# Attention maxima 28 units ahead, split after the turn, with four reciprocals in three batches

**Trace summary.** The page is one execution under the profiler, slowest core; times in us unless marked ns, Lnnn a source line. Parts: engine busy times, 40 slices in busy tenths (PEclk is TensorE's granted clock), DMA queues, the critical chain, the costliest instruction groups (busy, mean ns, idle before and its releaser), DMA issues. The chain is left out here.

```text
span 5019.9 us, 88346 instructions
## 1 busy us (share of the span) xinstructions
PE 4703.0 (94%) x30164; PEld 3627.2 (72%) x30165; DVE 3009.2 (60%) x5707; ACT 2266.4 (45%) x4559; POOL 2377.1 (47%) x1835
## 2 busy tenths in 40 slices
PE   6999996999999999999999699999899999999999
PEld 5788885655555555555556478888799987689999
DVE  6222227788888988898884622222555548665444
ACT  4222224466666666666663422222443435444443
POOL 1545424288888888888883044533411107420000
PEclk8999997899999999999999899999999999999999
DMA  7223228477778777877775723322533212151110
GB/s 224 78 88 104 90 73 293 159 153 155 148 146 158 153 154 156 158 153 154 156 152 155 231 73 103 98 92 81 175 104 95 95 68 82 60 191 58 51 51 31
DMA packets 262728, 627.54 MB, mean 125 GB/s; under 512 B 32688, under 2 KB 86960, under 8 KB 237872
## 3 DMA queue, kind: packets, MB, share of 16 engines
q0 software_dynamic: 71296, 350.79, 31.8%
q1 hardware_dynamic: 191024, 271.73, 16.9%
HBM read 262.74 MB, written 121.63 MB: 77 GB/s over the span
## 5 line engine op out<-in xcount | busy, mean ns | idle before, releaser
L1455 POOL TENSOR_TENSOR attend_pairs<-attend_pt 128x1024 f32<-128x1024 f32 x512 | 1249.0, 2455 | 290.2 <-ACT attend_pt L1417 289.9
L1469 DVE TENSOR_REDUCE attend_mx<-attend_am_ps 128x1 f32<-128x512 f32 x2048 | 1253.3, 677 | 185.0 <-PE attend_am_ps L1325 184.8
L1417 ACT ACTIVATE attend_pt<-attend_sc_ps 128x512 f32<-128x512 f32 x2048 | 1063.9, 614 | 408.1 <-PE attend_sc_ps L1313 399.4
L1313 PE MATMUL attend_sc_ps<-attend_qst,attention_kst 98*128 98x512 f32 x2048 | 825.9, 405 | 74.6 <-DMA attend_qst<-attend_mT 73.4
L1325 PE MATMUL attend_am_ps<-attention_kst,attend_qst 96*128 96x512 f32 x2048 | 867.8, 428 | 8.9 <-DMA attend_qst<-q_parts 8.8
L1325 PEld LDWEIGHTS attend_am_ps<-attention_kst,attend_qst 96*128 96x128 f32 x2048 | 393.6, 192 | 249.5 <-DVE attend_mx L1469 93.9
L1313 PEld LDWEIGHTS attend_sc_ps<-attend_qst,attention_kst 98*128 98x128 f32 x2048 | 390.3, 191 | 176.4 <-DMA attend_qst<-attend_mT 99.6
L718 DVE TENSOR_TENSOR expert_ac<-expert_gu_ps,expert_gl 128x512 f32<-128x512 f32 x144 | 99.5, 691 | 670.5 <-ACT expert_gl L682 670.2
L1340 PE MATMUL attend_pv_ps<-attend_pt,attention_v 128*32 128x256 f32 x8192 | 499.0, 384 | 0.0
L1340 PEld LDWEIGHTS attend_pv_ps<-attend_pt,attention_v 128*32 128x32 f32 x8192 | 247.6, 110 | 216.2 <-ACT attend_pt L1417 48.5
L1823 ACT ACTIVATE ffn_sg<-ffn_gu_ps,ffn_gs 128x256 f32<-128x256 f32 x352 | 166.7, 474 | 507.0 <-PE ffn_gu_ps L1744 506.9
(11 more groups left out here) (348 smaller groups left out, 9245.5 us busy)
## 6 DMA issues: line engine op xcount, KB each, us to landing
attend_pairs<-attend_pairs POOLq DMA_DIRECT2D x189, 1024.0 KB, 7.5
weights_raw<-experts_dram POOLq DMA_DIRECT2D x76, 512.0 KB, 4.1
ys<-expert_ob SPq DMA_DIRECT2D x144, 256.0 KB, 2.3
attend_pairs<-attend_pairs POOLq DMA_DIRECT2D x63, 512.0 KB, 7.9
attend_qst<-q_parts SPq DMA_DIRECT2D x192, 128.0 KB, 5.4
yn<-route_yb SPq DMA_DIRECT2D x64, 256.0 KB, 3.8
ffn_xb<-x SPq DMA_DIRECT2D x64, 256.0 KB, 2.8
ffn_rb<-x SPq DMA_DIRECT2D x64, 256.0 KB, 3.6
```

The lines of the kernel that those rows point to most:

```text
L1313: pe.matmul(sc[:, s % SBANKS, :], kst[0:KROWS + 2, o:o + P], qst[0:KROWS + 2, n % 2, hh:hh + 4, :], start=True, stop=True).then_inc(s_rdy, 1)
L1417: act.activation(pt[:, u % RING, g * 4 * P:(g + 1) * 4 * P], sc[:, s % SBANKS, :], ACT.Exp, scale=HD ** -0.5).then_inc(p_rdy, 1)
L1455: pool.tensor_tensor(pairs[:, slot(half, j), :], pt[:, 2 * p % RING, :], pt[:, (2 * p + 1) % RING, :], ALU.add).then_inc(pair_rdy, 1)
L1469: dve.tensor_reduce(mx[:, hh, block:block + 1], am[:, am_slot["max", a] % MBANKS, :], AX.X, ALU.max).then_inc(mx_rdy, 1)
```

**Starting point.**

| what | value |
|---|---|
| median of 3 runs | 5029.65 us |
| profiled execution, its own time | 5021.55 us |
| profiled execution, span | 5019.9 us |
| granted TensorE clock, mean of the span | 0.973 |
| PE busy | 4703.0 us (94%) |
| VectorE (DVE) busy | 3009.2 us (60%) |
| GpSimd (POOL) busy | 2377.1 us (47%) |
| ScalarE (ACT) busy | 2266.4 us (45%) |

**Computes.**

```python
q = (x @ q_w.T).reshape(b, s, 16, 32).transpose(0, 2, 1, 3)
k = x @ k_w.T
v = x @ v_w.T
scores = jnp.einsum('bhqd,bkd->bhqk', q, k) * SCALE
attn = jax.nn.softmax(scores, axis=-1)
out = jnp.einsum('bhqk,bkd->bhqd', attn, v)
```

**Change tried.**

`LEAD` goes from 24 to 28, and the turn of a half moves one batch (4 units) ahead with it. VectorE takes only the negated maximum before the turn; TensorE turns 8 rows in place of 16; VectorE then copies the turned rows out as FP32R and subtracts that copy from the turned rows in PSUM. The reciprocals, until now one in each of four batches, go one, two and one into three batches, and the multiply that follows them comes one batch earlier.

```diff
-LEAD = 24
+LEAD = 28
+SHARES_AT = ((0,), (1, 2), (3,), ())
...
-        msplit = mem.sb("msplit", [P, 2, HALF], F32R)
-        mT = mem.sb("mT", [2 * HALF, P])
+        mT = mem.sb("mT", [HALF, 2, P], F32R)
...
-            half, at = divmod(c + 2, PER_HALF)
+            half, at = divmod(c + 3, PER_HALF)
             return half if at == 0 and i == 3 and 0 <= half < HALVES else None
...
                     sp.dma_start(qst[row:row + 1, n % 2, h * HALF:(h + 1) * HALF, :].bitcast(F32),
-                                 mT[part * HALF:(part + 1) * HALF, :]).then_inc(m_in[h], 16)
+                                 mT[:, part, :].bitcast(F32)).then_inc(m_in[h], 16)
...
-                pe.wait_ge(ms_rdy, half + 1)
+                pe.wait_ge(neg_rdy, half + 1)
                 bank = am_bank(("turn", half))
-                pe.transpose(am[0:2 * HALF, bank, 0:P], msplit[:].rearrange("p s h -> p (s h)").bitcast(F32),
-                             const["ident"][:]).then_inc(mT_rdy, 1)
+                pe.transpose(am[0:HALF, bank, 0:P], neg[:], const["ident"][:]).then_inc(mT_rdy, 1)
...
-            def split(half):
+            def lowest(half):
                 h = half % 2
                 dve.wait_ge(mx_rdy, HPIECES * (half + 1))
+                dve.wait_ge(mT_rdy, half)
                 dve.tensor_reduce(neg[:], mx[:, h * HALF:(h + 1) * HALF, :], AX.X, ALU.max, negate=True).then_inc(neg_rdy, 1)
-                dve.wait_ge(mT_rdy, half + 1)
-                dve.tensor_reduce(msplit[:, 0, :], mx[:, h * HALF:(h + 1) * HALF, :], AX.X, ALU.max, negate=True).then_inc(neg_rdy, 1)
-                dve.wait_ge(neg_rdy, 2 * half + 2)
-                dve.tensor_tensor(msplit[:, 1, :], neg[:], msplit[:, 0, :].bitcast(F32), ALU.subtract).then_inc(ms_rdy, 1)
...
             def keep(half):
                 n, h = divmod(half, 2)
-                dve.wait_ge(mT_rdy, half + 2)
+                turned = am[0:HALF, am_slot["turn", half] % MBANKS, 0:P]
+                dve.wait_ge(mT_rdy, half + 1)
                 if half:
                     dve.wait_ge(m_in[1 - h], n * 32 + (32 if h else 0))
-                dve.tensor_copy(mT[:], am[0:2 * HALF, am_slot["turn", half] % MBANKS, 0:P]).then_inc(mT_kept, 1)
+                dve.tensor_copy(mT[:, 0, :], turned).then_inc(hi_kept, 1)
+                dve.wait_ge(hi_kept, half + 1)
+                dve.tensor_tensor(mT[:, 1, :], turned, mT[:, 0, :].bitcast(F32), ALU.subtract).then_inc(mT_kept, 1)
...
-                half, at = divmod(c + 3, PER_HALF)
+                half, at = divmod(c + PER_HALF, PER_HALF)
                 if at == 0 and 0 <= half < HALVES:
-                    split(half)
+                    lowest(half)
                 half, at = divmod(c - 2 * PER_HALF - 1, PER_HALF)
                 if half >= 0:
-                    shares(half, at)
-                    if at == PIECES - 1:
+                    for piece in SHARES_AT[at]:
+                        shares(half, piece)
+                    if at == 2:
                         output(half)
-            for half in range((BATCHES - 2 * PER_HALF - 1) // PER_HALF, HALVES):
-                for piece in range(max(0, BATCHES - PER_HALF * (half + 2) - 1), PIECES):
+            for half in range(HALVES - 2, HALVES):
+                for piece in range(PIECES):
                     shares(half, piece)
                 output(half)
```

More of the change, by code:

```diff
@@ L1229, in attention_stage @@
         w_in, whi_rdy = mem.sem("w_in"), mem.sem("whi_rdy")
-        am_rdy, mx_rdy, neg_rdy, ms_rdy, mT_rdy, mT_kept, s_rdy, p_rdy, pv_rdy, pair_rdy, sum_rdy, inv_rdy, o_rdy, vals_kept, sums_kept = (
-            mem.sem(n) for n in ("am_rdy", "mx_rdy", "neg_rdy", "ms_rdy", "mT_rdy", "mT_kept", "s_rdy",
+        am_rdy, mx_rdy, neg_rdy, mT_rdy, hi_kept, mT_kept, s_rdy, p_rdy, pv_rdy, pair_rdy, sum_rdy, inv_rdy, o_rdy, vals_kept, sums_kept = (
+            mem.sem(n) for n in ("am_rdy", "mx_rdy", "neg_rdy", "mT_rdy", "hi_kept", "mT_kept", "s_rdy",
                                  "p_rdy", "pv_rdy", "pair_rdy", "sum_rdy", "inv_rdy", "o_rdy",
@@ L1461, in _ @@
         def _(dve):
-            dve.sem_inc(mT_rdy, 1)
             def maxi(a):
```

**Forecast.** The prediction took TensorE to bound the attention stage. Its terms summed to a gain of 75 + 27 - 10 - 5 = 87 us, for a forecast of 4942 us, range 4905 to 4990.

**Outcome.** New time over old: 0.9752, so faster.

| | before | after |
|---|---|---|
| median | 5025.64 us (4 runs) | 4900.81 us (4 runs, 4899.48 to 4903.81) |
| ratio after to before | | 0.9752, 95% interval 0.9735 to 0.9769 |
| profiled execution, own time and span | 5021.55 and 5019.9 us | 4899.48 and 4897.9 us |

The kernel became 124.8 us faster. The prediction was 4942 us with a range from 4905 to 4990: the direction holds, the gain is larger than forecast, and the time lies 4 us outside the range.

What follows compares the result with a forecast made beforehand.

Steps and rivals of the forecast that it cites:

- TensorE bounds the stage: Attention stage: TensorE is the bounding engine, busy for 234.72 of 250 us, ahead of VectorE at 226.04.
- The rows' wait comes back, 75 us: TensorE's wait for the maxima's rows: issuing their DMAs one batch earlier returns nearly all of 75 us.
- VectorE's lateness in the turn's batch, 27 us less 10 for a longer copy-out: Turn's batch: removing the subtract ahead of the turn gains some 27 us; the longer copy-out holding its bank costs about 10.
- The reciprocals keep their total work.: VectorE's reciprocals: their total work stays the same; no gain or cost was entered in the sum.
- Start of the stage, 5 us: Start of the attention stage: one more batch of maxima that nothing hides, 8 of 0.677 us, costs 5 us.
- GpSimd as the next floor: Attention stage: GpSimd's work sets a floor of 22 us per half, below 24.8 but near enough to eat some gain.
- The way to a slower kernel: Attention stage: rows arrive later, their wait stays, the subtract stalls TensorE 0.6 us per half: 5075 us; chance of slower 0.03.

**Why the prediction was right in its direction and short in its size.**

**The main cause.** Before the change, VectorE came late into the batch in which TensorE turns the maxima. Its subtract of 128x8, both operands in SBUF, was held until GpSimd's running add ended: 1.40 us in the mean, against 0.17 us where no add ran. That cost twice in every half: 1.11 us in the turn's batch itself, and 1.37 us in the batch behind it, since the rows of maxima left 0.56 us behind a 1 MB fold of GpSimd's and TensorE waited for them. The change removes both, 2.48 us of 26.4 per half.

The length of the turn's batch followed the length of this one subtract. In a kernel with the lead of 28 and the new places of reciprocals and multiply, but the old split, the subtract starts at the very end of an add and takes 0.19 us, and the batch takes 6.08 us; with the lead of 28 alone it is 0.94 and 6.83 us, in the kernel before 1.40 and 7.21, and in the kernel before with GpSimd's fold held back behind the rows 2.06 and 8.65 (this batch in the mean, the others by median). In the first of these a reciprocal of 0.54 us has also left the place ahead of the batch; but with only the split moved, and the reciprocal still there, the batch takes 6.10 us as well. That the order of rows and fold made the rows late shows in the kernel with the fold held back: they landed after 2.45 us instead of 6.72.

Taken alone, the lead of 28 with the earlier turn gave 4905.92 us: it removes all of the rows' wait but only 0.38 of the 1.11 us in the turn's batch. The split behind the turn alone gave 4878.83 us: all of the 1.11, and 1.14 of the 1.37. The two together gave 4876.42 us, so the lead adds next to nothing to the split. The third part, the new places of reciprocals and multiply, gives 0.57 us per half back, and the whole change is at 4900.81 us, 0.9752 of the time before. Beside that third part the split's move is worth nothing: without it the kernel took 4897.95 us.

**TensorE bounds the stage.** Right. It was busy for 234.72 of 250 us and is for 249.76 now, and the time followed its batches.

**The rows' wait comes back, 75 us.** Right in kind, a little small. No wait for the rows is left, and the batch in which they are wanted went from 7.17 to 5.80 us, 88 us over 64 halves by medians and some 99 us with the few halves that waited longest. The prediction credited the earlier issue alone. That suffices (with the lead alone no such wait is left), but it is not needed: with the old lead and only the split moved, the wait fell from 68.0 to 4.0 us between 1000 and 2500 us, since the first of the rows' two DMAs then left 0.30 us ahead of the fold and the rows landed in 5.31 us instead of 6.72.

**VectorE's lateness in the turn's batch, 27 us less 10 for a longer copy-out.** This is the step that failed: the term was 17 us and measured 71 (7.21 to 6.10 us, times 64). It was sized by what the wait for the rows left over of TensorE's idle time, 0.4 us per half, although the turn's own wait, which the prediction cites as 0.62 us, is 40 us over 64 halves by itself. And idle time held only about half of the cost. The turn waited 0.61 us; behind it, the maxima's matmuls started 0.60 us apart instead of 0.47, paced by the banks that VectorE freed, and the profile shows such matmuls as 0.50 us of busy time with no gap. It also took 1.41 us for the subtract's own length, and left out that most of this was waiting for GpSimd's add. The 10 us for the longer copy-out did not come: the new subtract, with one operand in PSUM, takes 0.28 us every time, even inside an add of GpSimd's, and the turn's batch is 6.10 us with it and 6.08 with the old copy-out.

**"The reciprocals keep their total work."** True, and beside the point. The multiply moved along with them into a batch end with no slack; the sums batch went from 6.23 to 6.80 us, 36 us. With only the multiply put back, at 1.42 us even longer than the 1.30 us it takes in the whole change, the kernel took 4874.4 us, 26 less.

**Start of the stage, 5 us.** Right: from the first matmul for the maxima to the first one for the scores it is 33.4 us now (954.57 to 987.94) and was 28.6 (952.80 to 981.38).

The sum with the measured terms is 88 + 71 - 36 - 5 = 118 us, against 125 measured and 87 forecast: two errors of opposite sign, +54 and -36, and 13 us on the rows. The -36 hid part of the +54: without it the time would have lain further outside the range.

**GpSimd as the next floor, which might eat some.** Not seen. Its adds grew from 2.45 to 2.71 us in the mean, yet the plain batches stayed at 5.80 us.

**The way to a slower kernel** supposed that the rows' wait stays and the subtract stalls TensorE between maxima. (Its own terms, 38 and 5 us on 5030, give 5073 us and not 5075.) Neither happened in the change. Its second half does exist elsewhere: when GpSimd's fold alone was put behind the rows, the rows' wait went to nothing and the kernel still took 0.9971 of the time before, because GpSimd's adds then held the subtract to 2.06 us in the mean. Removing TensorE's longest wait was worth 0.3% while the collision ahead of it stayed and grew.

What stays open: which instant of GpSimd's add and VectorE's subtract meet in a given kernel could be read off each trace, but not foretold; the runs do not say how to foretell it.

**What to carry to other kernels.**

Measure an engine that feeds the bounding one through a ring of banks by the length of whole batches, from one first instruction to the next: the pace it imposes hides in busy time, and here idle time showed half of its cost. Put small VectorE instructions with two SBUF operands where no add of GpSimd's runs or one is about to end, or give them an operand in PSUM. Put side work of VectorE at the end of a batch in which TensorE has extra work. Issue a small transfer that is waited for ahead of a large one that is not, and look at what the engine that issues the large one then meets. Take parts of a combined change apart even when it wins: here one part alone was worth more than the whole.

**What the runs showed of the hardware.**

A VectorE TENSOR_TENSOR with both operands in SBUF, begun while GpSimd's add of 128x1024 ran, never ended before that add. The 128x8 subtract took 0.17 us where no add ran (once in each kernel that has it) and otherwise ended some 0.03 us behind the add, whether 0.14, 0.90 or 1.36 us of it was left (medians of three kernels); with the fold held back it was in some halves held through the next add too, up to 4.4 us. It took 0.19, 0.94, 1.40 and 2.06 us in the mean in four kernels. The 128x256 multiply took 0.43 us alone and otherwise ended some 0.29 us behind the add, and it took 1.42 us in the mean in the kernel in which it had most to wait for. The subtract that reads PSUM took 0.28 us in every kernel that has it, though 62 or 63 times of 64 it began inside an add, which it did not wait for, and the reductions from PSUM kept their 0.68 us. The Trainium skill, "SBUF — State Buffer", section "Who interferes with whom", says that a VectorE instruction with two SBUF inputs contends with a GpSimd instruction that reads SBUF, and that one with at most one such input, outside the modes that use two ports, does not; the traces agree on both.

The order of issue of transfers mattered although they are on different queues. The rows are 8 KB in two DMAs of SyncE, the second issued 0.69 us behind the first; GpSimd's fold is one accumulating transfer of 1 MB. With both row DMAs behind the start of the fold (0.56 and 1.24 us) the rows had landed 6.72 us after the first issue, with the first 0.30 us ahead and the second 0.38 behind 5.31 us, and with both ahead (the first by 1.14 us) 2.45 us. The Trainium skill, "DMA: Bandwidth & Descriptors", section "Queues, rings and completion order", has each DMA engine take turns between its queues packet by packet; no run here shows the turns themselves, and what the order was worth is 1.4 us for one of the two DMAs ahead and 4.3 us for both.

After TensorE's 3.27 us wait for the rows in the kernel before, the granted clock was 0.51 (the 1.2 GHz level) from 1409.75 to 1415.68 us, and 1.00 (2.4 GHz) in the next batch; after the usual wait of 1.1 us it stayed at 1.00. With no such waits left it is 1.00 in each of the six stretches of 250 us from 1000 to 2500 us, where three of them had 0.97 to 0.99 before.
